# Second half of the first shared feed-forward moved behind its experts, with its weights loaded again; the load back of the experts' rows and the next attention's first image placed within it

## The chip, the cores and the metric

The kernel runs on one core of one Trainium2 chip. The metric is the device time of one execution in microseconds (us). Before the change it is 1887.76 us, the median of three runs (1886.02 to 1888.89).

## The reference, cut to what matters

Four images of 256 pixels with 512 channels go through four layers: an attention over the pixels of an image (L0), a scan of a 512x512 product over the rows of an image, forth and back (L1), and then two transformer-like layers on T = 1024 tokens of width 512 (four sequences of 256). The change touches the third layer's feed-forward and the beginning of the fourth:

```python
t = _to_tokens(x)
t = t + _L2_attn_ref(_ln_t(t), ...)                 # 16 heads, no mask
t = t + _L2_ffn_ref(_ln_t(t), ...)                  # below
t = t + _L3_attn_ref(_ln_t(t), ...)                 # own layernorms, 16 heads, causal, then a GELU feed-forward
t = t + _L3_ffn_ref(_ln_t(t), ...)                  # shared feed-forward + 4 of 16 experts

def _L2_ffn_ref(x, gate_w, base_gate_up, base_down, expert_gate_up, expert_down):   # I, E, K = 1024, 8, 2
    base_y = _silu_mul(x @ base_gate_up) @ base_down          # (512, 2048), (1024, 512)
    probs = softmax(xf @ gate_w)
    w, idx = top_k(probs, 2); w = w / w.sum()
    comb = zeros((n, 8)).at[arange(n)[:, None], idx].add(w)
    for e in range(8):
        y = _silu_mul(xf @ expert_gate_up[e]) @ expert_down[e]
        out = out + comb[:, e:e + 1] * y
    return out + base_y
```

## The kernel before, in words

The program holds five instruction streams, one for each engine (`pe`, `act`, `dve`, `pool` and `sp` in the code), which are written out by hand in program order and meet on semaphores. TensorE multiplies and transposes, ScalarE and VectorE move, split and combine, GpSimd does small integer work and the indirect DMAs, and SP does nothing but start direct DMAs, in the order in which they are written; an instruction whose wait has not come holds back all that stand behind it on its engine. So the order of work around the change is the order of the code on each engine.

Every fp32 product is made from parts. ScalarE copies an operand to a rounded form (the high part), VectorE subtracts that from the operand (the low part), and TensorE makes the three products high-high, high-low, low-high into one PSUM bank. A weight is therefore only usable after a copy of ScalarE and, behind it, a subtraction of VectorE.

The shared feed-forward of the third layer is `dense(2)`. It runs over two halves of 512 tokens, and in each over nf = 8 chunks of 128 of the 1024 hidden features. A chunk's up product (`up`, L675) is 24 matmuls for the gate and the up columns into two banks, which the activation and the product on VectorE turn into a hidden tile; the down product of the chunk before (`down`, L1003) is 12 matmuls that add into four banks for the 512 tokens. At the end of a half `sums_out` adds these four banks to the residual rows `R`. The chunk's weights are split just ahead: `up_high`/`up_low` (L1169, L1525; GU) and the down part (L1887; DN). The base weights (4 MB `in_base_gu`, 2 MB `in_base_d`) are loaded at the start of the program and stay in the upper half of `WAB`.

The first half also carries the routing: the norm's remaining tiles, the gate logits, the choice of two experts for a token (`choose`), and the places of the tokens in a list of 128-token tiles sorted by expert (`place`). GpSimd scatters the slots to device memory, SP reads them back as a table (L478, TBL), and VectorE makes the token numbers of the 23 tiles from it (`slot_tokens`, L1852).

`experts(2)` then runs over the tiles. GpSimd gathers a tile's 128 rows (L612, into SC), TensorE flips them (L679), they are split into parts, and the expert's up (L1068) and down (L1088) products follow; VectorE copies the result out (L1968) and GpSimd stores the rows by an indirect DMA to `ytok` (L623). SP loads each new expert's weights (L452 and L460, into WC), ahead of the products by the semaphores of the expert before.

After the last tile `load_back(2)` waits for all stores and reads the rows of `ytok` back in eight loads of 512 KB (L474). The fourth layer's `attention(3)` takes them in its `stats`: VectorE adds the two expert rows of each token, weighted, to `R` (`combine`, L1535), makes the statistics of the row (L1558, L1559), GpSimd the root, VectorE the normalised row (L1567, L1569), TensorE flips it (L679), ScalarE applies scale and shift and takes the high part (L1184, L1188), VectorE the low part (L1583). Then the projections of the first image start (`maps`, L675). Two tiles of 128 tokens make an image; the four images follow each other, and each image's `stats` stands within the image before. The attention's own four weights (1 MB each, `in_wq` to `in_wo`) are loaded into WC when the last expert's weights have been split, and their parts are made by L1413 (ScalarE, high) and L1543 (VectorE, low).

## Time and profile before

| what | value |
|---|---|
| median of the timed runs | 1887.76 us |
| the profiled execution's own time | 1883.66 us |
| its span in the trace | 1881.7 us |
| TensorE: busy on matmuls | 1737.3 us, 92% of the span, 9644 instructions |
| TensorE: busy on weight loads | 1438.8 us, 76% |
| VectorE busy | 1028.6 us, 55% |
| ScalarE busy | 703.5 us, 37% |
| GpSimd busy | 339.7 us, 18% |
| chain that ended last: TensorE's share | 70% |
| DMA | 174.11 MB, mean 93 GB/s |

The span is the time from the first to the last instruction in the trace, 2.0 us less than the device time of the same execution. Busy times are shares of the whole span, so they say nothing on one stage; the weight loads run beside the matmuls. The chain that ended last is the sequence of work that is found by going back from the last instruction, at each step to what released it.

### The profile page before, as it was taken

How to read it: one execution, taken by the hardware profiler on the slowest of the kernel's cores; microseconds unless marked ns; L12 is line 12 of the kernel's file. 1: busy time of each engine (PE TensorE's matmuls, PEld its weight loads, DVE VectorE, ACT ScalarE, POOL GpSimd, SP SyncE). 2: the span in 40 equal slices, each digit the busy share in tenths (PEclk: the TensorE clock that was granted, in tenths of full speed). 3: DMA queues.
4: the chain of work that ended last, by engine and by line, in shares of the span. 5: the costliest groups of instructions: out<-in, count | busy, mean ns of one | idle time of the engine just before them, and what ended most of it. 6: DMA issues, size and time to landing. Idle time of an engine off the chain costs nothing.

```text
span 1881.7 us, 31899 instructions
## 1 busy us (share of the span) xinstructions
PE 1737.3 (92%) x9644; PEld 1438.8 (76%) x9645; DVE 1028.6 (55%) x1830; ACT 703.5 (37%) x1490; POOL 339.7 (18%) x452
## 2 busy tenths in 40 slices
PE   8998999889989999999758897799998899999898
PEld 3998777667868888888646775688877788888787
DVE  2324577767445435556356667634467464656665
ACT  1410344433324424344232345444442243444433
POOL 0300100003001122223020001500005243433200
PEclk9999899989999999999978897899999999999899
DMA  8000000000213443544420003100330454556451
GB/s 338 0 1 0 1 1 1 18 29 1 90 43 129 164 167 117 206 157 166 175 83 1 1 1 135 45 1 12 107 112 1 116 190 139 172 188 212 157 184 40
DMA packets 77431, 174.11 MB, mean 93 GB/s; under 512 B 16257, under 2 KB 22561, under 8 KB 72737
## 3 DMA queue, kind: packets, MB, share of 16 engines
q1 hardware_dynamic: 66080, 141.45, 21.3%
q0 software_dynamic: 11264, 31.53, 4.9%
q8 instruction: 52, 0.85, 0.2%
q14 instruction: 35, 0.28, 0.1%
HBM read 150.87 MB, written 22.08 MB: 92 GB/s over the span
## 4 chain that ended last, share of the span: by engine, by line
PE 70%; DVE 11%; issue 3%; ACT 3%; DMA 2%; DVEq 1%; POOL 0%; SPq 0%; ACTq 0%; POOLq 0%
PE PS L675 24%; PE PS L1068 18%; PE PS L1088 9%; PE PS L1003 9%; PE PS L679 6%; PE PS L809 2%; PE PS L846 2%; DVE SC L1622 1%; DMA WC<-in_e_gu 1%; DVE WE L1935 1%; DVE mx L1611 1%; DVE stat L1494 1%; DVEq L401 0%; DVE R L1535 0%; DMA H<-in_e_d 0%
## 5 line engine op out<-in xcount | busy, mean ns | idle before, releaser
L1068 PE MATMUL PS<-WE,XE 128*128 128x512 f32 (+1 forms) x1944 | 399.3, 363 | 8.4 <-DVE WE L1935 7.3
L1068 PEld LDWEIGHTS PS<-WE,XE 128*128 128x128 f32 x1944 | 341.4, 191 | 50.9 <-issue 9.2
L675 PE MATMUL PS<-XH,GU 128*128 128x512 f32 x864 | 279.7, 392 | 7.9 <-DVE GU L1525 7.7
L1088 PE MATMUL PS<-WE,XE 128*128 128x512 f32 (+1 forms) x855 | 214.8, 403 | 12.6 <-DVE WE L1935 6.9
L679 PE MATMUL PS<-CST,SC 128*128 128x128 f32 (+2 forms) x1149 | 173.8, 288 | 49.3 <-DVE SC L1569 21.5
L1003 PE MATMUL PS<-DN,HID 128*128 128x512 f32 x840 | 205.8, 394 | 10.6 <-DVE HID L1907 8.4
L679 PEld LDWEIGHTS PS<-CST,SC 128*128 128x128 f32 (+2 forms) x1149 | 140.4, 147 | 85.7 <-issue 32.3
L675 PEld LDWEIGHTS PS<-XH,GU 128*128 128x128 f32 x864 | 163.2, 189 | 44.6 <-DVE GU L1525 9.4
L1088 PEld LDWEIGHTS PS<-WE,XE 128*128 128x128 f32 (+1 forms) x855 | 158.6, 191 | 46.3 <-DVE WE L1935 7.6
L1003 PEld LDWEIGHTS PS<-DN,HID 128*128 128x128 f32 x840 | 158.3, 190 | 45.4 <-DVE HID L1907 10.6
L1935 DVE TENSOR_TENSOR WE<-WC,WE 128x704 fp32r<-128x704 f32 (+1 forms) x112 | 162.5, 1490 | 53.1 <-ACT WE L1348 43.2
L675 PE MATMUL PS<-XL,GU 128*128 128x512 f32 x432 | 168.9, 391 | 0.0
L1210 ACT ACTIVATE SC<-PS,nm 128x256 f32<-128x256 f32 (+1 forms) x256 | 110.9, 448 | 97.2 <-DVE nm L1616 97.2
L1956 DVE TENSOR_TENSOR SC<-PS,SC 128x512 f32<-128x512 f32 (+1 forms) x81 | 47.4, 607 | 149.5 <-ACT SC L1364 148.2
L1364 ACT ACTIVATE SC<-PS 128x512 f32<-128x512 f32 (+1 forms) x81 | 40.8, 531 | 222.4 <-PE PS L1068 221.1
L1348 ACT ACTIVATE WE<-WC 128x704 fp32r<-128x704 f32 (+1 forms) x96 | 106.8, 1161 | 41.9 <-PE PS L1068 21.6
L733 PE MATMUL PS<-XT,WC 128*128 x960 | 111.4, 276 | 0.4 <-DVE XT L1481 0.3
L733 PEld LDWEIGHTS PS<-XT,WC 128*128 128x128 f32 x960 | 110.3, 192 | 1.6 <-issue 0.4
L1907 DVE TENSOR_TENSOR HID<-SC,HID 128x512 fp32r<-128x512 f32 x70 | 49.7, 710 | 93.8 <-ACT HID L1331 93.8
L675 PEld LDWEIGHTS PS<-XL,GU 128*128 128x128 f32 x432 | 81.7, 189 | 16.8
L622 POOL COPY gidx<-TBL 128x1 int32 (+1 forms) x60 | 25.5, 426 | 379.7 <-DVE SC L1968 379.7
L1968 DVE COPY SC<-PS 128x512 f32<-128x512 f32 x60 | 41.4, 690 | 90.6 <-PE PS L1088 90.5
(267 smaller groups left out, 2566.8 us busy)
## 6 DMA issues: line engine op xcount, KB each, us to landing
WC<-in_e_gu SPq DMA_DIRECT2D x16, 2048.0 KB, 8.4
WC<-in_e_gu SPq DMA_DIRECT2D x32, 704.0 KB, 4.3
WC<-in_e_d SPq DMA_DIRECT2D x16, 1024.0 KB, 7.2
H<-in_e_d SPq DMA_DIRECT2D x16, 512.0 KB
WAB<-in_fw SPq DMA_DIRECT2D x3, 2048.0 KB, 9.0
WAB<-in_base_gu SPq DMA_DIRECT2D x1, 4096.0 KB, 23.6
xrows<-SC SPq DMA_DIRECT2D x16, 256.0 KB, 2.0
WAB<-ytok SPq DMA_DIRECT2D x8, 512.0 KB, 7.6
```

The costliest lines, as they stand in the source:

```text
L675: last = nc.tensor.matmul(out, lhsT, rhs, start=n == 0, stop=n == len(pairs) - 1)
L679: return nc.tensor.transpose(out, src, ident if ident_ is None else ident_)
L733: mm = nc.tensor.matmul(PS[:, o, 0:B * WW], wc_1[:, k, P * o:P * o + P], XT5[:, k, :, bass.ds(h, 1), :], start=k == 0, stop=k == KC - 1, s ...
L1003: last = nc.tensor.matmul(PS[:, 4 + i, :], lhsT, rhs, start=f == 0 and n == 0, stop=f == nf - 1 and n == 2)
L1068: last = nc.tensor.matmul(PS[:, 2 * blk + part, 0:bw], lhsT, rhs, start=k == 0 and m == 0, stop=k == KC - 1 and m == 2)
L1088: last = nc.tensor.matmul(PS[:, 7, :], lhsT, rhs, start=m == 0 and p == 0, stop=m == 1 and p == len(pairs) - 1)
L1210: last = nc.scalar.activation(PR[:, n % 2, h, t, 0:w], score_banks(n)[:, h, PIX * t:PIX * t + w], ACT.Exp, bias=nm[:, c:c + 1], scale=SCAL ...
L1348: nc.scalar.activation(e_gu[l][0][:, 2 * h + k, :], e_in[l][h][:, k, :], ACT.Copy).then_inc(s[f"hi{h}"], 1)
L1907: v.tensor_tensor(hid_l[c % 2], hid[:, c % 2, :], hid_h[c % 2].bitcast(F32), ALU.subtract).then_inc(s["hl"], 1)
L1935: v.tensor_tensor(dst, full, high.bitcast(F32), ALU.subtract).then_inc(s[name], 1)
L1956: v.tensor_tensor(h_e[:, blk, 0:bw], PS[:, 2 * blk + 1, 0:bw], sg_e[:, blk, 0:bw], ALU.mult).then_inc(s["hh"], 1)
L1968: v.tensor_copy(ysb[:, u, :], PS[:, 7, :]).then_inc(s["ye"], 1)
```

## The change

The second half of `dense(2)` is made after the experts instead of ahead of them: the order of the program is `dense(2)` first half, `experts(2)`, `dense(2)` second half, `attention(3)`, on TensorE, ScalarE and VectorE alike. The token numbers are made in the last chunk of the first half. Because the experts' own weights and parts overwrite the base weights, these are loaded a second time: the gate and up weights into WC, the down weights into the lower half of WAB. The columns of the second half's tokens keep places of their own meanwhile (`XL2` in H), and some of the experts' parts get other places for it (`HL2`, `hT_h`, `hT_l`, `xgT_h`, `xgT_l`).

The load back is cut in two: four loads, then the attention's weights (now into WAB), then four more loads, each of which waits until a place of the first four has been used (`Y_PLACES` is 4 for this layer). The combines of all eight tiles stand in the second half's chunks 1, 2, 4 and 5 (counted from 0), two tiles in each. Chunk 3 carries the statistics and the normalised rows of the next attention's first image, chunk 6 the statistics of its second image. In the last chunk TensorE flips the first image's rows, ScalarE makes its columns and the high parts of the first two attention weights, and VectorE the low parts. The first projections of the attention use other PSUM banks (`FIRST_BANKS`), since four banks still hold the second half's sums.

```diff
-        base_gu, base_d = chunks(WAB[:, HALF:HALF + 8192]), chunks(WAB[:, HALF + 8192:2 * HALF], 8)
+
+        base_gu = [of.rearrange("p (k g n) -> p g k n", k=KC, g=2) for of in (WAB[:, HALF:HALF + 8192], WC[:, :])]
+        base_d = [chunks(of, 8) for of in (WAB[:, HALF + 8192:2 * HALF], WAB[:, 0:4096])]
...
-        yk = {2: [WAB[:, 1024 * t:1024 * t + 1024].rearrange("p (j n) -> p j n", j=K2) for t in range(NT)]}
+        yk = {2: [WAB[:, c:c + 1024].rearrange("p (j n) -> p j n", j=K2) for c in (20480, 21504, 22528, 23552)] * 2}
...
+            def stores_done(l):
                 for u in range(2):
                     sp.wait_ge(exp_[l][f"ys{u}"], table(sp, stores, u, 8 * NT3 + 32, 16))
                     sp.sem_inc(tick, 1)
+
+            def load_back(l, first, to):
+                k = EXP[l]["k"]
                 src = ytok[l][0:k * T, :].rearrange("(k n) c -> n k c", k=k)
-                for t in range(NT):
-                    if l == 3 and t >= Y_PLACES:
-
-                        sp.wait_ge(cmb["add"], HEAD + t - Y_PLACES + 1)
+                for t in range(first, to):
+                    if t >= Y_PLACES[l]:
+
+                        sp.wait_ge(cmb["add"], HEAD + NT * AT[l] + t - Y_PLACES[l] + 1)
                     sp.dma_start(yk[l][t], src[t * P:t * P + P, :, :]).then_inc(cmb[f"y{t // 2}"], 16)
...
             last = table(sp, ordi, NT2 - 1, E2 - 1)
             for name in ("lo0", "lo1", "dl"):
                 sp.wait_ge(exp_[2][name], HEAD + 2 * last + 2)
+            sp.wait_ge(ld_base, 32)
+            sp.dma_start(chunks(WC[:, :]), a["base_gu"].rearrange("(k p) n -> p k n", p=P)).then_inc(ld_base, 16)
+            last = table(sp, tiles, 0, NT2, 1)
+
+            sp.wait_ge(exp_[2]["gu"], HEAD + KC * last)
+            sp.sem_inc(tick, 1)
+            sp.wait_ge(ld_base, 48)
+            sp.dma_start(base_d[1], a["base_d"].rearrange("(k p) n -> p k n", p=P)).then_inc(ld_base, 16)
+            stores_done(2)
+            load_back(2, 0, 4)
             for n, w in enumerate(("wq3", "wk3", "wv3", "wo3")):
                 sp.dma_start(w_3[n], a[w].rearrange("(k p) n -> p k n", p=P)).then_inc(ld_a3[n // 2], 16)
-            last = table(sp, tiles, 0, NT2, 1)
-            load_back(2)
+            load_back(2, 4, NT)
...
+                        if l == 2 and half and f == nf - 1:
+
+                            pe.wait_ge(s["hm"], HEAD + c)
+                            att_rows(B, 0, 0)
+                            att_rows(B, 1, 1)
...
-                pe.wait_ge(ffn["ye"], HEAD + NT * NORM[l] + (8 if l == 2 else 4))
+                pe.wait_ge(ffn["ye"], HEAD + NT * NORM[l] + 4)
...
             attention(2)
-            dense(2, (0, 1))
+            dense(2, (0,))
             experts(2)
+            dense(2, (1,))
...
+                    if l == 2 and n == nf:
+                        act.wait_ge(ld_base, 64)
...
+                    if l == 2 and n == 2 * nf - 1:
+
+                        act.wait_ge(s["dl"], HEAD + c + 1)
+                        att_columns(3, B, 0, 0)
+                        att_columns(3, B, 1, 1)
+                        act.wait_ge(ld_a3[0], 32)
+                        for m in range(2):
+                            nc.scalar.activation(w3[0][m], w_3[m], ACT.Copy).then_inc(split["h"], 1)
...
-            dense(2, 0, 2 * FFN[2]["f"])
+            nf = FFN[2]["f"]
+            dense(2, 0, nf)
             experts(2)
-            for m in range(2):
-                act.wait_ge(ld_a3[0], 32)
-                nc.scalar.activation(w3[0][m], w_3[m], ACT.Copy).then_inc(split["h"], 1)
+            act.wait_ge(ld_base, 48)
+            up_high(2, nf)
+            dense(2, nf, 2 * nf)
...
-                        if n == (nf - 1 if l == 3 else 2 * nf - 2):
+                        if n == nf - 1:
                             slot_tokens(l)
+                    if l == 2 and n > nf:
+
+                        m = n - nf
+                        if m in (1, 2, 4, 5):
+                            for u in range(2):
+                                combine(2, (2 * m - 2 if m < 3 else 2 * m - 4) + u)
+                        if m == 3:
+                            att_stats(3, B, 0)
+                            att_stats(3, B, 1)
+                            att_norm(3, B, 0)
+                            att_norm(3, B, 1)
+                        if m == 6:
+                            att_stats(3, B + 1, 0)
+                            att_stats(3, B + 1, 1)
+                        if m == 7:
+                            att_columns_low(3, B, 0, 0)
+                            att_columns_low(3, B, 1, 1)
+                            low_weight(0)
+                            low_weight(1)
...
-            dense(2, 0, 2 * FFN[2]["f"])
+            dense(2, 0, FFN[2]["f"])
             experts(2)
+            dense(2, FFN[2]["f"], 2 * FFN[2]["f"])
```

Three places show how the order moves. The first is SP's queue behind the loop over the experts' tiles. Before, the attention's four weights come first and all eight loads of the experts' rows behind them (TENSOR_LOAD and ISA belong to a wait whose count is read from the table):

```order
L491 DMA WC<-in_wq 128x4x512
L491 DMA WC<-in_wk 128x4x512
L491 DMA WC<-in_wv 128x4x512
L491 DMA WC<-in_wo 128x4x512
...
L401 TENSOR_LOAD TBL
L401 ISA x2
L474 DMA WAB<-ytok 128x2x512 x8
L496 DMA OB<-in_fb 128x512
```

After the change the two reloads of the base weights lead, the rows come in two groups of four, and the attention's weights stand between them:

```order
L507 DMA WC<-in_base_gu 128x4x2048
...
L513 DMA WAB<-in_base_d 128x8x512
...
L416 TENSOR_LOAD TBL
L416 ISA x2
L490 DMA WAB<-ytok 128x2x512 x4
L517 DMA WAB<-in_wq 128x4x512
L517 DMA WAB<-in_wk 128x4x512
L517 DMA WAB<-in_wv 128x4x512
L517 DMA WAB<-in_wo 128x4x512
L490 DMA WAB<-ytok 128x2x512 x4
L521 DMA OB<-in_fb 128x512
```

Two loads are new, and the attention's weights moved from ahead of the rows to between them. The second place is VectorE at the end of the first feed-forward and the start of the experts. Before, the token numbers are made one chunk ahead of the end of the second half (L1887 to L1907 are the down weight's low part, the hidden product and its low part of one chunk, L1870 the sums, L1935 the experts' low parts):

```order
L1890 TENSOR_TENSOR SC<-PS,SC 128x512
L1907 TENSOR_TENSOR HID<-SC,HID 128x512
L1852 TENSOR_SCALAR token<-TBL 128x23
L1887 TENSOR_TENSOR DN<-WAB,DN 128x512
L1890 TENSOR_TENSOR SC<-PS,SC 128x512
L1907 TENSOR_TENSOR HID<-SC,HID 128x512
L1870 TENSOR_TENSOR R<-PS,R 128x512 x4
...
L1935 TENSOR_TENSOR XE<-PS,XE 128x512
L1935 TENSOR_TENSOR WE<-WC,WE 128x2048 x4
```

After the change they are made behind the last chunk of the first half, right ahead of the sums:

```order
L1946 TENSOR_TENSOR DN<-WAB,DN 128x512
L1949 TENSOR_TENSOR SC<-PS,SC 128x512
L1966 TENSOR_TENSOR HID<-SC,HID 128x512
L1911 TENSOR_SCALAR token<-TBL 128x23
L1929 TENSOR_TENSOR R<-PS,R 128x512 x4
...
L2013 TENSOR_TENSOR XE<-PS,XE 128x512
L2013 TENSOR_TENSOR WE<-WC,WE 128x2048 x4
```

So the token numbers and the experts' first instructions now stand at the end of the half in which the slots are scattered. The third place is VectorE between the last expert and the first projection of the attention. Before, behind the low parts of two attention weights (WL) and the last results (SC), it is the combines, statistics and normalised rows of the first image:

```order
L1543 TENSOR_TENSOR WL_56<-WC,WHQK_58 128x2048 x2
...
L1968 COPY SC<-PS 128x512
...
L1535 SCALAR_TENSOR_TENSOR R<-WAB,wk,R 128x512 x2
L1558 BN_STATS stat<-R 128x6
L1559 BN_AGGR mv<-stat 128x2
L1567 TENSOR_SCALAR H<-R,mv,rstd 128x512
L1569 TENSOR_SCALAR SC<-R,mv,rstd 128x512
...
L1583 TENSOR_TENSOR XNL_61<-WAB,XNH_60 128x4x128 x2
```

After the change the statistics and normalised rows of that image stand in the second half's chunk 3, between a hidden tile's low part and the low part of the weights of chunk 5 (GU):

```order
L1966 TENSOR_TENSOR HID<-SC,HID 128x512
L1606 BN_STATS stat<-R 128x6
L1607 BN_AGGR mv<-stat 128x2
...
L1616 TENSOR_SCALAR H<-R,mv,rstd 128x512
L1618 TENSOR_SCALAR SC<-R,mv,rstd 128x512
L1616 TENSOR_SCALAR H<-R,mv,rstd 128x512
L1618 TENSOR_SCALAR SC<-R,mv,rstd 128x512
L1582 TENSOR_TENSOR GU<-WC,GU 128x1024
```

and its last chunk ends with the columns' low parts, two attention weights and the sums:

```order
L1966 TENSOR_TENSOR HID<-SC,HID 128x512
L1626 TENSOR_TENSOR XNL_60<-WAB,XNH_59 128x4x128 x2
L1599 TENSOR_TENSOR WL_57<-WAB,WH_56 128x2048 x2
L1929 TENSOR_TENSOR R<-PS,R 128x512 x4
L1660 COPY XT<-PS 128x512
```

So the chain from the combines to the flipped rows has moved into the chunks, and the low parts of the columns and of two weights stand directly ahead of the first projection.

## Rows read from the trace of the kernel before

**Rows 1.** Waits of TensorE: instruction waiting <- releaser: total us, times, longest.
```profile
PE PS L679 <- DVE SC L1569: 21.5, 3, 17.3
```

**Rows 2.** Chain of waits, 905 to 1010 us: start, duration, engine and line.
```profile
924.82 7.32 PE PS L1088 x24
...
943.53 0.71 DVE stat L1558
...
951.71 0.47 DVE SC L1569
...
953.38 1.51 ACT WAB L1184 x4
...
955.57 0.70 DVE XNL L1583
956.32 10.17 PE PS L675 x72
...
978.40 0.94 PE PS L679 x6
```

**Rows 3.** The same chain around the first experts' start.
```profile
492.40 5.44 PE PS L675 x24
...
541.44 3.03 PE PS L1003 x12
...
547.03 0.67 PE PS L679 x4
...
552.59 12.96 PE PS L1068 x48
```

**Rows 4.** Timeline of SP, VectorE and GpSimd: start, duration, instruction, [wait before].
```profile
475.57 0.37 SPq L478 DMA_DIRECT2D TBL<-slot_dst  x1
...
478.77 1.70 SPq L452 DMA_DIRECT2D WC<-in_e_gu  x2
...
500.84 1.23 DVE L1525 TENSOR_TENSOR GU<-WAB,GU 128x1024 fp32r<-128x1024 f32 x1 [0.26 <-ACT GU L1169]
...
533.14 0.17 DVE L1852 TENSOR_SCALAR token<-TBL 128x23 int32<-128x23 int32 x1
...
535.14 1.02 POOL L612 DMA_INDIRECT SC<-xrows,gidx  x1 [0.51 <-POOL gidx L611]
...
911.15 0.39 SPq L491 DMA_DIRECT2D WC<-in_wq  x1
```

**Rows 5.** The gathers' line, 530 to 930 us: issue in ns, then landing.
```profile
L612 POOL DMA_INDIRECT SC<-xrows,gidx x21: 972/988/2240, 535.1 to 874.3; - x21
...
DMA to landing us min/median/max: 3.2/6.7/8.8
```

**Rows 6.** DMA issues: count, KB of each, median us from issue to landing.
```profile
WC<-in_e_gu SPq DMA_DIRECT2D x16, 2048.0 KB, 8.4
...
WAB<-in_base_gu SPq DMA_DIRECT2D x1, 4096.0 KB, 23.6
...
WAB<-in_base_d SPq DMA_DIRECT2D x1, 2048.0 KB, 27.8
...
TBL<-slot_dst SPq DMA_DIRECT2D x1, 11.5 KB, 4.4
...
SC<-xrows,gidx POOLq DMA_INDIRECT x60, 3.7
```

**Rows 7.** Timeline, parts of the attention's weights under the last experts.
```profile
923.65 3.71 ACT L1413 ACTIVATE WHQK<-WC 128x2048 fp32r<-128x2048 f32 x2
...
925.59 4.50 DVE L1543 TENSOR_TENSOR WL<-WC,WHQK 128x2048 fp32r<-128x2048 f32 x2 [0.99 <-ACT WHQK L1413]
```

**Rows 8.** Timeline within the next attention's first image.
```profile
1014.44 1.53 DVE L1535 SCALAR_TENSOR_TENSOR R<-WAB,wk,R 128x512 f32<-128x512 f32 x2
...
1017.54 0.69 PE L679 MATMUL PS<-CST,WAB 128*128 128x128 f32 x2 [3.55 <-DVE WAB L1631]
```

**Rows 9.** Windows of 10 us: length, busy PE PEld DVE ACT POOL, clock, DMA, GB/s.
```profile
920.00:930.00 10.00, 7.82 (x32) 6.22 (x31) 6.39 (x5) 4.68 (x4) 1.17 (x2) 0.83 0.50 185
```

More of the change, by code:

```diff
@@ L242, in build, with x_low @@
         xh, xl = chunks(XH[:, :]), chunks(XL[:, :])
+        xl2 = XL2[:, :].rearrange("p (b k n) -> p k b n", b=2, k=KC)
+        def x_low(l, k, half):
+            return xl2[:, k, :, :] if l == 2 and half else xl[:, k, 512 * half:512 * half + 512]
         gu_h, gu_l = ([GU[:, 2048 * u + 1024 * m:2048 * u + 1024 * m + 1024].rearrange("p (g k n) -> p g k n", g=2, k=KC)
@@ L752, in parted, with att_rows @@
                 return [(high[0], high[1]), (high[0], low[1]), (low[0], high[1])]
+            def att_rows(b, t, bank):
+                pe.wait_ge(att["xn"], HEAD + 2 * b + t + 1)
+                for k in range(KC):
+                    last = flip(PS[:, bank, P * k:P * k + P], xn[:, t, P * k:P * k + P])
+                last.then_inc(att["tp"], 1)
             def attention(l):
@@ L766, in attention @@
                     pe.wait_ge(made, 4)
-                def rows_flip(b, t, bank):
-                    pe.wait_ge(s["xn"], HEAD + 2 * b + t + 1)
-                    for k in range(KC):
-                        last = flip(PS[:, bank, P * k:P * k + P], xn[:, t, P * k:P * k + P])
-                    last.then_inc(s["tp"], 1)
                 def maps(b, name, i, bank):
@@ L1218, in context_high @@
                     nc.scalar.activation(cth[:, g, :], A["full"][g % 2], ACT.Copy).then_inc(s["ch"], 1)
[L1220 to L1222 removed]
+                if l == 2:
+                    columns(b0, 0, 0)
+                    columns(b0, 1, 1)
+                else:
                     act.wait_ge(ld_a3[1], 32)
[L1225 to L1227 removed]
+                    for m in (2, 3):
+                        nc.scalar.activation(w3[0][m], w_3[m], ACT.Copy).then_inc(split["h"], 1)
+                keys_out(b0, 0, FIRST_BANKS[l][1])
                 exps(b0, 0)
[L1229 removed]
+                keys_out(b0, 1, FIRST_BANKS[l][3])
                 for b in range(b0, b0 + B):
@@ L1511, in norm_low @@
                 at = slice(P * n, P * n + P)
-                v.tensor_tensor(xl[:, :, at], full, xh[:, :, at].bitcast(F32), ALU.subtract).then_inc(lnp["low"], 1)
+                to = xl2[:, :, n // 2 - 2, P * (n % 2):P * (n % 2) + P] if l == 2 and n >= 4 else xl[:, :, at]
+                v.tensor_tensor(to, full, xh[:, :, at].bitcast(F32), ALU.subtract).then_inc(lnp["low"], 1)
             def gate_parts(l):
@@ L1543, in low_weight, with row, att_stats, att_norm @@
                 v.tensor_tensor(w3[1][m], w_3[m], w3[0][m].bitcast(F32), ALU.subtract).then_inc(split["l"], 1)
+            def row(img, t, of):
+                return of[:, 2 * img + t, :]
+            def att_stats(l, b, t):
+                s, b0 = att, B * AT[l]
+                own(v.bn_stats(stat[:, :], row(b - b0, t, R)))
+                v.bn_aggr(mv[:, t, :], stat[:, :]).then_inc(s["var"], 1)
+                dve.wait_ge(s["var"], HEAD + 2 * b + t + 1)
+            def att_norm(l, b, t):
+                s, b0 = att, B * AT[l]
+                img = b - b0
+                dve.wait_ge(s["rstd"], HEAD + 2 * b + t + 1)
+                dve.wait_ge(s["tp"], HEAD + 2 * b)
+                if l == 3:
+                    v.tensor_scalar(row(img, t, HR), row(img, t, R), mv[:, t, 0:1], rstd[:, t:t + 1], ALU.subtract, ALU.mult)
+                r = rstd if l == 2 else rstd2
+                v.tensor_scalar(xn[:, t, :], row(img, t, R), mv[:, t, 0:1], r[:, t:t + 1], ALU.subtract, ALU.mult).then_inc(s["xn"], 1)
+            def att_columns_low(l, b, t, bank):
+                s, A = att, ATT[l]
+                xnh, xnl = A["xn"]
+                dve.wait_ge(s["xh"], HEAD + 2 * b + t + 1)
+                q = slice(P * t, P * t + P)
+                src = A["xf"][:, :, q] if l == 3 else chunks(PS[:, bank, :])
+                v.tensor_tensor(xnl[:, :, q], src, xnh[:, :, q].bitcast(F32), ALU.subtract).then_inc(s["xl"], 1)
             def attention(l):
```

221 lines of the change are left out of this document (100 added, 121 removed).

## Prediction, with its whole working

> **What bounds the kernel now.** The time is a chain of TensorE work with a few holes in it, so I looked for the holes first and for their causes second. The list of waits by engine puts one wait of TensorE far above all others: 17.3 us, on VectorE's normalised row of the second attention's first image [rows 1]. The chain of work around that place tells the story in order of time. The last down product of the first experts starts at 924.82 and ends 7.32 later, at 932.1. The next projection, 72 matmuls, begins at 956.32. That is a hole of 24.2 us, in which the experts' rows are stored, loaded back, combined, normalised, flipped and split, one after the other, with TensorE doing eight transposes [rows 2]. At 978.40 it reaches the first transposes of the softmax weights, so the start of this attention costs 22.1 us behind the hole [rows 2].
>
> A second, smaller hole stands ahead of the experts. The shared feed-forward's last down product ends at 541.44 + 3.03 = 544.5, the first token tile is flipped at 547.03 and the first expert product starts at 552.59: 8.1 us [rows 3]. Here everything the experts need (slots, gathered rows, weights) has been lying ready for a long time, because the routing ends about when the first half does [rows 4] and a whole second half of some 65 us stood behind it. The reader is to see that the change takes this cover away and puts it at the other hole.
>
> **The change, term by term.** A chunk of the feed-forward is 24 matmuls in 5.44 us [rows 3] and a down product of half as many of the same shape, 2.72 by the same rate: 8.16 us, eight of them 65.3 us. This work moves as it is; only what stands at its two ends changes.
>
> *A: the hole ahead of the experts.* Without the second half the dense products end at 544.5 - 65.3 = 479.2. The slot table is read by SP at 475.57, after the last scatter has landed [rows 4], and takes 4.4 us [rows 6], so VectorE makes the tokens at 480.0, now with nothing else to do. From that instruction to the issue of the first gather it was 535.14 - 533.14 = 2.0 us [rows 4], so the gather goes out at 482.0. How long it takes is the open size. Among the first experts' 21 gathers, which run beside weights, the fastest took 3.2 us, the median 6.7, the slowest 8.8 [rows 5]; the median over all 60 is 3.7 [rows 6]. At 482.0 the first expert's 4 MB of weights, issued at 478.77 [rows 4], are on the way, so I take the middle of 6.7 and 8.8, 7.75: landing at 489.7. From the flip to the first product it took 552.59 - 547.03 = 5.56 [rows 3], so TensorE starts at 495.3, a hole of 16.1 instead of 8.1. Term: **+8.0**, with 3.2 us +3.5 and with 8.8 us +9.1. The Trainium skill, "DMA: Bandwidth & Descriptors", section "Issuing engines are not separate DMA queues", says that DMAs started from SP and from GpSimd share the same 16 engines and interleave. This speaks against the change: by it the weights on SP's queue slow the gather on GpSimd's, as the 6.7 us shows, and the sum is the one I use; by the median of all gathers it would be 4.1 us better.
>
> *B: the hole behind the experts.* The reloads come first. The gate and up weights are issued where the attention's weights were, at 911.15 [rows 4]. A 2 MB expert load takes 8.4 us [rows 6], so 4 MB take at most two of these: 928. The conversions of the first chunk (1.2 on VectorE [rows 4], about as much on ScalarE) end by 930.4, under the expert product that ends at 932.1. The down weights follow, 8.4 more: 936.5, while their first use comes only after two up products, at 943. So the reloads cost nothing; without that cover each microsecond of lateness is one of TensorE. On SP's queue the attention's own four weights now stand behind both reloads, the wait for the stores and half of the load back, so they leave near 940 instead of 911; 4 MB are there by 957, and ScalarE wants them after 1000. The load back goes out where it did; before, its first rows were combined by 943.5 [rows 2], and now they are wanted about 13.7 us after 932.1, behind the second chunk's 2 x 5.44 and its hidden tile. The combines sit in four chunks, four of 0.75 each (half of 1.53 [rows 8]), 3 us where VectorE has more than that to spare: nothing.
>
> The fourth chunk carries the statistics and normalisation of the first image. From the first statistics to the last normalised row it took 951.71 + 0.47 - 943.53 = 8.65 us, mostly GpSimd's roots, with VectorE waiting in line [rows 2]. What is queued behind is the conversion of the next weights. In the trace this runs 3.0 us after an up product has ended (492.40 + 5.44 and 500.84 [rows 3, 4]), lasts 1.2, and its product starts 2.72 + 5.44 + 2.72 = 10.9 after that end: slack 6.65. So 2.0 us of stall. In the last chunk TensorE flips two tiles (1.1) and makes two down products; it is free 6.5 us after the last up product. ScalarE, done with the chunk about 2.3 after it, makes the two column tiles at 955.57 - 953.38 = 2.2 each [rows 2], then one weight copy, 3.71 / 2, and VectorE its low part, 4.50 / 2 [rows 7]: 10.8. These weight copies stood under the experts' last product; now they are late, and TensorE waits 4.3 us. The hole of 24.2 becomes 1.1 + 2.0 + 4.3 = 7.4. Term: **-16.8**, from -12 (stall and tail each twice as long) to -20 (neither the stall nor a part of the tail).
>
> *C: from the first projection to the first softmax transposes.* 22.1 us remain mostly products. Two combines of 1.53 and the second image's statistics leave VectorE there: between 0 and -3.1, I take **-1.0**, as most of the stretch is TensorE's own.
>
> *D: the combines inside the first two images.* Each image has two pairs of 1.53 in consecutive units. VectorE has no gap there, and TensorE then waits 3.55 us for it [rows 8]. Removing 3.06 per image gives between 0 and -6.1; the wait is larger than what is removed, so I go near the upper end: **-5.0**.
>
> Sum: 8.0 - 16.8 - 1.0 - 5.0 = -14.8. The profiled execution took 1883.66 and would take 1868.9; the median of the timed runs is 1887.76, 4.1 above it, so the forecast is **1873.0 us**. A measurement of this kernel tells about 0.2% (3.8 us) from no change.
>
> **The rivals.**
>
> *The reloads are late (slower).* At launch the same two loads took 23.6 and 27.8 us [rows 6]. If they did so here, the first would land at 934.8 and the second, which waits for it, at 962.6. The first up product would start some 5 us late, and the first down product, its hidden tile behind ScalarE's wait for the down weights, at 966 instead of 948, 18 more: -14.8 + 23 = +8.2, 1896. It decides from a landing of the down weights near 954. Against it: at launch both stood behind all the other first loads, and the experts' loads of the same rows take 8.4. Chance 0.07.
>
> *The hole only moves.* If gather, slots and weights together came 15 us later than in A, nothing is left: 1888. Nothing in the trace is that slow; 0.05.
>
> *The gather is not slowed.* A is +3.5 to +4.0 and the time 1869. The bulk of the weights is one long queue and the gather only 256 KB; 0.15.
>
> *The combines were never on the path.* VectorE would be as late for other reasons (reductions, copies), D is nothing, 1878. The 3.55 us wait speaks against it; 0.15.
>
> *The clock.* After a wait of 2.2 us, 24 matmuls took 7.32 [rows 2] instead of 5.44, 1.9 more, and the granted clock of that stretch was 0.83, between the two levels of 1.2 and 2.4 GHz [rows 9]. If both holes of the changed kernel are each followed by such a group and a half more than now, that is 5.6: 1879. The holes of before were followed by slow matmuls too, which is why I give it 0.10. The Trainium skill, "TensorE: Matmul & The Clock Gate", section "HAM oscillation — how this bites in real kernels", says that waits between groups of matmuls put TensorE back to the lower clock and that each such group then starts slow; by this rule a longer hole ahead of the experts and the new short one are this rival, and the 7.32 agrees.
>
> **How the numbers follow.** The forecast itself has 0.48; with 0.15, 0.15 and 0.10 for the rivals that stay faster, faster has 0.88, no change 0.05, slower 0.07. With every term at its best the sum is 3.5 - 20 - 3.1 - 6.1 = -26, with every one at its worst 9.1 - 12 = -3. Both ends at once are unlikely: from 1863 to 1882 I expect 8 of 10.
>
> **What would show it.** A: the first expert product about 16 us after the last dense one, a gather landing 6 to 9 us after its issue. B: the second half's first up product following the last expert product at once; a stall of some 2 us before the sixth up product; some 4 us ahead of the first projection. D: TensorE's two waits of 3.55 shrinking to about a half. Wrong would be a wait of ScalarE for a reloaded weight, a gather beyond 9 us, or a wait for the rows loaded back inside the second half.

## The result and the profile after

The changed kernel takes 1866.58 us (median of 4 runs, 1866.04 to 1867.06), the kernel before 1887.81 in the same measurement. The ratio is 0.9888 with a 95% interval of 0.9871 to 0.9906: 21.2 us faster. The forecast was 1873.0, the range 1863 to 1882.

The profiled execution after has a span of 1865.2 us, 16.5 less than the one before. TensorE is busy 5 us less with the same 9644 matmuls, so the rest of the gain, some 11 us, is idle time. This is the first part of its page, busy time, share of the span and instructions:

```profile
span 1865.2 us, 31909 instructions
...
PE 1732.1 (93%) x9644; PEld 1433.5 (77%) x9645; DVE 1028.5 (55%) x1830; ACT 703.1 (38%) x1490; POOL 342.7 (18%) x452
```

**Ahead of the experts** the chain of waits (start, duration, what) answers to [rows 3] and [rows 4] (L704 is the transpose, L1107 and L1127 the experts' up and down products, L700 and L1037 the products that were L675 and L1003):

```profile
471.74 7.44 DMA slot_dst<-choice,H
...
479.20 4.34 DMA TBL<-slot_dst
...
483.56 0.19 DVE token L1911
...
485.56 6.80 DMA SC<-xrows,gidx
...
492.50 1.10 PE PS L704 x4
...
496.05 2.30 DVE WE L2013
...
498.49 13.47 PE PS L1107 x48
```

The last dense product ends at 480.4 (474.40 + 5.98 in TensorE's timeline). From there everything is one chain: the last scatter's landing, the table, the gather, the flip, the split of the first weights. The hole is 18.1 us instead of 8.1.

**Behind the experts** the second half's first up product follows the last expert product at once. The chain and TensorE's timeline (in brackets the wait ahead of an instruction and what ended it):

```profile
878.61 10.88 PE PS L700 x48
...
945.47 1.90 ACT WH L1388
...
947.40 2.30 DVE WL L1599
...
949.84 10.34 PE PS L700 x72
```

```profile
917.37 0.50 PE L700 MATMUL PS<-XH,GU 128*128 128x512 f32 x1 [0.69 <-DVE GU L1582]
...
949.84 0.36 PE L700 MATMUL PS<-XNH,WH 128*128 128x256 f32 x1 [4.05 <-DVE WL L1599]
```

The first projection comes 71.2 us after the first up product, of which 65.3 are the second half's own work: 5.9 us are left of the 24.2 in [rows 2]. They are the two flips (0.9), the wait behind the normalised rows (0.7), slower matmuls right behind that wait (0.3) and the wait for the first weight's low part (4.05).

**Within the next attention's first two images** the window runs from the first image's first reciprocal of the softmax sums to the third image's. The columns are length, then busy time and instructions of PE, PEld, DVE, ACT and POOL, then the granted clock of TensorE as a share of full speed (1.00 is 2.4 GHz, 0.50 the lower level of 1.2 GHz; a value between them is a mean), then DMA share and GB/s. Before and after:

```profile
987.03:1096.99 109.96, 96.60 (x708) 76.21 (x708) 71.00 (x164) 41.21 (x164) 8.85 (x28) 0.88 0.00 1
```

```profile
979.89:1077.53 97.64, 89.27 (x708) 69.75 (x708) 65.17 (x157) 41.17 (x164) 8.85 (x28) 0.96 0.00 1
```

VectorE has lost 5.8 us of work here, and the stretch 12.3. TensorE's idle time fell by 5.0, from 13.4 to 8.4, and the same 708 matmuls took 7.3 us less, at a granted clock of 0.96 instead of 0.88.

Not all of this belongs to the combines. An image's heads are worked on two at a time (a unit), with a reciprocal after every second unit. From the first to the second reciprocal (the expectations below call this the first pair of units) there is no combine in either program, and the same 82 matmuls took 15.17 us before and 12.96 after. The rest of the stretch, where the combines stood, is this before and after:

```profile
1002.20:1096.99 94.79, 82.47 (x629) 65.64 (x626) 64.38 (x148) 35.63 (x139) 8.85 (x28) 0.93 0.00 1
```

```profile
992.85:1077.53 84.68, 77.35 (x629) 60.95 (x626) 58.55 (x141) 35.60 (x139) 8.85 (x28) 1.00 0.00 1
```

So 10.1 of the 12.3 us lie there, 5.0 of idle time and 5.1 of slower matmuls. The wait of [rows 8] is now 1.04 us:

```profile
1005.67 0.44 PE L704 MATMUL PS<-CST,WAB 128*128 128x128 f32 x2 [1.04 <-DVE WAB L1698]
```

The two profiles step by step (us): up to the dense products' end +1.2, hole ahead of the experts +10.0, experts +0.6, hole behind them -18.3, from the first projection to the first reciprocal -0.7 (30.71 to 30.05), the two images -12.3, the rest +3.0. Together -16.5.

The first and the last of these are no work of the change. In the other profiles of this study the first down product starts between 421.8 and 424.5, and from the third image to the end it is 784.3 to 788.0 us where the computation is whole.

### The profile page after: what moved, and what is told of

It is laid out like the page before. It is cut to its first block, busy times and chain, and to the rows that moved or that the text cites. A ratio compares the mean times of both kernels' runs of the same rounds, so it can differ in the third digit from the quotient of the medians.

```text
span 1865.2 us, 31909 instructions
## 1 busy us (share of the span) xinstructions
PE 1732.1 (93%) x9644; PEld 1433.5 (77%) x9645; DVE 1028.5 (55%) x1830; ACT 703.1 (38%) x1490; POOL 342.7 (18%) x452
## 4 chain that ended last, share of the span: by engine, by line
PE 66%; DVE 10%; issue 4%; DMA 3%; ACT 3%; POOL 3%; DVEq 1%; SPq 0%; POOLq 0%; ACTq 0%
PE PS L700 21%; PE PS L1107 18%; PE PS L1127 9%; PE PS L1037 7%; PE PS L704 6%; POOL slot_dst L628 2%; PE PS L834 2%; PE PS L871 2%; DMA SC<-xrows,gidx 1%; DVE WE L2013 1%; DVE SC L1689 1%; DMA WC<-in_e_gu 1%; DVEq L416 1%; DMA slot_dst<-choice,H 1%; DMA TBL<-slot_dst 1%
## 5 line engine op out<-in xcount | busy, mean ns | idle before, releaser
L1107 PE MATMUL PS<-WE,XE 128*128 128x512 f32 (+1 forms) x1944 | 399.8, 363 | 8.4 <-DVE WE L2013 7.3
L1107 PEld LDWEIGHTS PS<-WE,XE 128*128 128x128 f32 x1944 | 341.7, 191 | 51.1 <-issue 8.8
L700 PE MATMUL PS<-XH,GU 128*128 128x512 f32 x864 | 279.1, 392 | 8.6 <-DVE GU L1582 8.4
L1037 PE MATMUL PS<-DN,HID 128*128 128x512 f32 x840 | 205.7, 395 | 10.6 <-DVE HID L1966 8.4
L1127 PE MATMUL PS<-WE,XE 128*128 128x512 f32 (+1 forms) x687 | 201.0, 407 | 13.3 <-DVE WE L2013 7.3
L704 PE MATMUL PS<-CST,SC 128*128 128x128 f32 (+2 forms) x1149 | 173.6, 287 | 41.7 <-DMA SC<-xrows,gidx 18.8
L704 PEld LDWEIGHTS PS<-CST,SC 128*128 128x128 f32 (+2 forms) x1149 | 140.5, 147 | 76.9 <-issue 32.1
L700 PEld LDWEIGHTS PS<-XH,GU 128*128 128x128 f32 x864 | 162.9, 188 | 45.4 <-DVE GU L1582 10.5
L1037 PEld LDWEIGHTS PS<-DN,HID 128*128 128x128 f32 x840 | 158.2, 190 | 45.4 <-DVE HID L1966 10.6
L700 PE MATMUL PS<-XL,GU 128*128 128x512 f32 x432 | 168.5, 390 | 0.0
L1127 PEld LDWEIGHTS PS<-WE,XE 128*128 128x128 f32 (+1 forms) x687 | 127.2, 192 | 40.4 <-DVE WE L2013 8.0
L700 PEld LDWEIGHTS PS<-XL,GU 128*128 128x128 f32 x432 | 81.5, 189 | 16.7
```

Source lines behind the costliest of these rows:

```text
L700: last = nc.tensor.matmul(out, lhsT, rhs, start=n == 0, stop=n == len(pairs) - 1)
L704: return nc.tensor.transpose(out, src, ident if ident_ is None else ident_)
L1037: last = nc.tensor.matmul(PS[:, 4 + i, :], lhsT, rhs, start=f == 0 and n == 0, stop=f == nf - 1 and n == 2)
L1107: last = nc.tensor.matmul(PS[:, 2 * blk + part, 0:bw], lhsT, rhs, start=k == 0 and m == 0, stop=k == KC - 1 and m == 2)
L1127: last = nc.tensor.matmul(PS[:, 7, :], lhsT, rhs, start=m == 0 and p == 0, stop=m == 1 and p == len(pairs) - 1)
```

## The experiments

Times are medians of the timed runs; changes are against 1866.6 (after) or the median of before measured beside the run (1886.8 to 1888.5).

**1. Before, profiled again.** No edit.

> The kernel before, once more and unchanged, for a second profile. In the two profiles the stretch from the third image's first pair of sums to the end of the program was 784.7 us before (1096.99 to 1881.7) and 787.7 after (1077.53 to 1865.2), 3.0 longer, though no line of it was changed. Theory: that is chance between executions, and this profile shows a stretch nearer to 787.7 and a span near 1885. Rival: the change cost 3 us there (places, banks), and this profile shows 784.7 within 0.5 again.

Measured: 1883.09, span 1881.2, last stretch 784.8. The theory as put falls: before shows the same length twice, as the rival had it. But the whole program with edits elsewhere showed 784.3 to 788.0, so the 3 us are not the change's either: 784.3 in the changed kernel with more additions, 788.0 in the one with earlier weight copies, both with the changed places and banks. The two images' stretch was 108.0 here instead of 110.0. The difference lies in the first pair of units, 12.93 us at a granted clock of 0.69 instead of 15.17 at 0.57; the rest of the stretch was 95.1 and 94.8. So two executions of one program differ by 2.2 us in that pair.

**2. Before without four combines.**

```diff
-                    if l == 3:
+                    if l == 3 and b - b0 < 2:
                         combine(2, b - b0, b - b0, t)
```

> The kernel before, leaving out the addition of the experts' rows for the third and fourth image (the four combines that stand inside the attention's first and second image). After the change these two images together took 12.3 us less, twice the 6.1 of the combines themselves. Theory: the combines alone do that, in part their own time, in part TensorE's slower clock behind each wait: 1875.5 us, the span of these two images 97.6 instead of 110.0, granted clock 1.00 there. Rival 1: the combines give back at most their own 6.1 and the rest comes from something else in the change (other banks, other places): 1881.7 or more. Rival 2: they were never on the path: 1887.8.

Measured: 1885.54, ratio 0.9992 (0.9983 to 1.0001). By the total the theory would be dead, but the trace says otherwise. The two images took 97.61 us at the clock of the changed kernel:

```profile
990.90:1088.51 97.61, 89.25 (x708) 69.75 (x708) 65.11 (x157) 41.16 (x164) 8.86 (x28) 0.96 0.00 1
```

What the program lost again lies in the next layer. Leaving out rows changes its inputs and so its routing. The expert up products of that stretch, before and here:

```profile
L1068 PE MATMUL PS<-WE,XE x936: 317/322/655, 1490.7 to 1770.2; 128*128 128x352 f32 x188
```

```profile
L1068 PE MATMUL PS<-WE,XE x960: 317/322/657, 1484.0 to 1773.2; 128*128 128x352 f32 x192
```

One token tile more: the experts took 302.2 us (1483.96 to 1786.11) instead of 291.3 (1490.67 to 1782.01). The run was badly designed for its total; the next one repairs that.

**3. Before with these combines made earlier, nothing left out.**

```diff
                 values_out(b0, 1, 5)
+                if l == 3:
+                    for img in (2, 3):
+                        combine(2, img, img, 0)
+                        combine(2, img, img, 1)
```

(and the edit of experiment 2)

> The kernel before with the four combines of the third and fourth image made ahead of the attention's first pair of heads instead of within its first and second image; nothing is left out this time, so that the next layer's routing stays as it is. Theory (within these images the four combines, 6.1 us, cost 12.3 from the first image's first pair of sums to the third's): this stretch is 97.6 instead of 107.7 to 110.0 us, and in the stretch ahead of it they lengthen the start by 3 to 6.1, so that 4 to 9 us are gained: 1879 to 1884. Rival: the stretch shrinks by the combines' own 6.1 and the start grows by as much: 1888.

Measured: 1874.95, ratio 0.9944 (0.9930 to 0.9958), 11.9 us less than before, more than I expected.

```profile
989.91:1086.25 96.34, 87.99 (x703) 68.53 (x701) 65.01 (x156) 41.16 (x164) 8.86 (x28) 0.96 0.01 1
```

Without the first pair of units the stretch is 84.65 us, as in the changed kernel (84.68) and against 94.8 and 95.1 in the two profiles of before. So the place of the combines by itself makes these 10 us, and this single edit of before brings more than half of the change's gain. At their new place (980.4 to 986.6) the combines lie beside the flips, scale and shift of the second image's rows, where VectorE has time to spare: from the last expert product to the first reciprocal it is 57.7 us instead of 54.9 and 56.3 in the two profiles of before.

**4. After with additions put back.**

```diff
+                if l == 3 and b - b0 >= 2:
+                    at = row(b - b0, t, R)
+                    for j in range(2):
+                        own(v.scalar_tensor_tensor(at, at, 0.0, at, ALU.mult, ALU.add))
                 own(v.bn_stats(stat[:, :], row(b - b0, t, R)))
```

> The changed kernel with two operations of VectorE more ahead of each of the four statistics of the third and fourth image, of the same kind and size as the combines (each adds zero times a row to the row, so the values stay). Theory that the combines within the first two images cost twice their own time: 1866.6 + 12.3 = 1878.9, and windows with a granted clock below 1.00 in these images again. Rival: only their own time or less: 1872.7 or below.

Measured: 1868.99 (1867.5 to 1873.2), only 2.4 more; by the total this is the rival's range (1872.7 or below), not the theory's 1878.9. The stretch grew by 7.6:

```profile
977.61:1082.88 105.27, 92.39 (x708) 72.75 (x708) 70.45 (x164) 41.16 (x164) 8.84 (x28) 0.93 0.00 1
```

So the price is again above the 5.3 us that VectorE gained in work, with the clock down to 0.93, though less than the 12.3 of before (without the first pair of units it is 92.2 instead of 84.7, 7.5 more, against 10.1). This execution had an early start and a short end (2.3 and 3.4 us less than the profile after), which hides the rest; whether the total of 2.4 has another cause stays open.

**5. After with an uncovered reload.**

```diff
+            sp.wait_ge(exp_[2]["du"], HEAD + 2 * all_tiles)
             sp.wait_ge(ld_base, 32)
...
```

> The changed kernel with the first reload (gate and up weights of the base) held back until the last expert's down product is done, so that nothing covers it. It then leaves at about 878.7 instead of 857.7 and lands 12.4 later, 891; two conversions of about 1.1 each stand behind it, so the second half's first up product starts near 893.4 instead of 878.6. Theory (each microsecond of lateness is one of TensorE, all else keeps its cover): 14.8 more, 1881.4. Rival: the combines, the statistics and the first image also slip against the chunks, since the rows are loaded back later too, 3 to 10 more: 1884 to 1891. Rival: the loads run faster alone, 8 to 10 us: 1877 to 1879.

Measured: 1881.47, 14.9 more. The load left at 876.78, took 12.3, and TensorE waited:

```profile
891.55 0.77 PE L699 MATMUL PS<-XH,GU 128*128 128x512 f32 x1 [14.87 <-issue]
```

So without its cover the reload's lateness became a wait of TensorE. That wait is not the whole price: the 48 matmuls behind it took 13.57 us at a granted clock of 0.81, instead of 10.88 at 1.00. Nothing slipped behind them, as from the first up product to the first projection it is 73.9 us instead of 71.2, the same 2.7. Elsewhere this execution was shorter than the profile after, by 1.6 us in the last expert product (5.75 instead of 7.34) for one, so how the timed runs' 14.9 divide is not shown. In the changed kernel the reload left at 857.65 and landed at 870.1, 8 us ahead of the first product that needs it.

**6 and 7. After with the first expert's weights issued ahead of the slot table, and then also split first.**

```diff
             store_rows(2, 0, NT)
+            sp.wait_ge(rou["tid"], HEAD + 1)
+            gate_up_in(2, table(sp, tei, 0, E2 - 1), 0)
             slots_in(2)
```

(the loop issues them for later experts alone; in 7 `columns(0)` stands behind the splits on ScalarE and VectorE)

> The changed kernel with the first expert's gate and up weights issued as soon as the routing has named the expert, ahead of the slot table on SP's queue, so that they have landed when the first gather goes out. In three profiles of the changed program the first gather took 6.8 us or more with these weights on their way. Theory (the weights slow it): the gather takes 3.2 to 3.7, the first flip comes 3.1 to 3.6 earlier, what follows it stays (6.0 from the flip to the first expert product), 1863.2. Rival: the gather is as slow alone, 6.8, and the time stays at 1866.6. Rival: the weights now slow the scatters that are still going out, the slot table comes later by as much, 1866.6 or above.

> The same, and the first expert's weights are split ahead of the first tile's columns on ScalarE and VectorE (7.3 us on ScalarE, 8.9 on VectorE, from the end of the dense products at 480.4), which then happens while the slot table and the gather are under way. Theory (both the gather and the splits behind it set the start of the experts): the first product waits for the gather, the flip (1.1) and the columns (0.6 and 0.7) alone, near 491.3 instead of 498.5: 7.2 less, 1859.4. Rival: the splits end later than the gather (near 490.5 on VectorE) and the columns stand behind them: 492.5, 1860.6. Rival: only the gather counts, as the run before: 1863.2.

Measured: 1869.78 and 1873.91, 3.2 and 7.3 more. For 6 the rival with the slowed scatters was right; for 7 none of the three came. The chain of 6 shows both sides:

```profile
471.13 15.31 DMA slot_dst<-choice,H
...
492.74 3.34 DMA SC<-xrows,gidx
```

The gather, now without weights beside it, took 3.34 us instead of 6.80, so the weights had slowed it. But the last scatter took 15.3 instead of 7.4. All scatters' times to landing, after and in run 7:

```profile
DMA to landing us min/median/max: 5.1/6.4/7.4
```

```profile
DMA to landing us min/median/max: 4.8/13.0/17.5
```

The weights suffered too: 31.4 us at worst in run 7 instead of 12.9 in the changed kernel, so that ScalarE waited 7.3 us for them ahead of the columns. Run 7 has another fault: VectorE makes the token numbers ahead of the splits, so it waited 16.06 us for the slot table, and its low parts, 8.9 us, began only at 497.1, behind the sums. They set the first product at 506.6. So VectorE's splits were not made while the table was under way, as the expectation assumed they would be.

**8. After with half of the weights held back.** SP waits for the first gather ahead of the second 2 MB; the first quarter is split ahead of the columns.

```diff
                             if h and l == 2:
+                                sp.wait_ge(s["xg0"], 16)
                                 sp.wait_ge(s["dl"], HEAD + 2 * o)
```

> The changed kernel with the first expert's second 2 MB of gate and up weights held until the first gather has landed, and the first quarter of the weights split ahead of the first tile's columns. No weights are on the queues while the scatters go out, and 2 MB instead of 4 beside the gather. Theory: the gather takes about 5 us instead of 6.8; the first 2 MB land near 489.7 as before and their first quarter is split by 493.9 instead of 498.4, the columns follow by 494.6: 3.8 less, 1862.8. Rival: the held half lands so late (near 498) that TensorE waits for the third quarter, and only 0 to 2 remain: 1865 to 1866.6. Rival: the gather is as slow beside 2 MB, and the columns set the start: 2 less.

Measured: 1859.87 (ratio to before 0.9862, 0.9847 to 0.9877), 6.7 less than after. The start is now set by the first weights:

```profile
480.45 8.17 DMA WC<-in_e_gu
...
488.64 1.92 ACT WE L1404
...
490.58 2.29 DVE WE L2020
...
492.88 0.61 DVE XE L2020
...
493.53 13.65 PE PS L1108 x48
```

The dense products ended at 479.5, the hole is 14.0 instead of 18.1. Against the profile after the hole explains 4 of the 6.7 us; against the five other profiles with this start unedited (16.6 to 17.2) it is about 3. The rest is not explained by it.

**9. After with the attention's first weights copied earlier.**

```diff
+                    if l == 2 and n == 2 * nf - 1:
+                        act.wait_ge(ffn["wl"], HEAD + c + 1)
+                        act.wait_ge(ld_a3[0], 32)
+                        for m in range(2):
+                            nc.scalar.activation(w3[0][m], w_3[m], ACT.Copy).then_inc(split["h"], 1)
                     act.wait_ge(s["g"], HEAD + c + 1)
```

(the copies behind the columns are dropped; VectorE makes the first low part behind this chunk's down weight and the second ahead of the columns' low parts)

> The changed kernel with the copies of the next attention's first two weights (ScalarE, 3.7 us together) moved ahead of the last chunk's activation, and VectorE's low parts (4.5) one ahead of that chunk's hidden product and one ahead of the columns' low parts. Theory (the tail ahead of the first projection is the columns and then these weights, TensorE waits 4.0 for the first low part and 1.8 for the columns): the wait of 4.0 goes, the columns' low part ends some 0 to 0.7 later: 3.3 to 4.0 less, 1862.9. Rival: the last chunk's hidden tile slips behind the moved work by as much as 2 us, 1865. Rival: the first projection then waits for the second weight, 1866.6.

Measured: 1863.43 (1857.4 to 1867.5), 3.2 less, with a wide spread. The wait of 4.05 is gone, as this row shows:

```profile
945.64 0.35 PE L700 MATMUL PS<-XNH,WH 128*128 128x256 f32 x1 [0.61 <-issue]
```

In its profile 2.5 us are lost again in the attention's first pair of units: these 82 matmuls took 15.45 us at a clock of 0.55, against 12.96 at 0.69 in the profile after.

```profile
974.22:989.67 15.45, 14.41 (x82) 10.86 (x82) 6.61 (x18) 5.58 (x25) 0.00 (x0) 0.55 0.01 2
```

```profile
979.89:992.85 12.96, 11.92 (x82) 8.80 (x82) 6.62 (x17) 5.57 (x25) 0.00 (x0) 0.69 0.01 2
```

TensorE's idle time is 1.04 in both. Before shows both values too (15.17 and 12.93 in its two profiles), so the loss is not shown to come from the edit.

**10. After with the normalised rows one chunk later.**

```diff
+                        if m == 4:
                             att_norm(3, B, 0)
                             att_norm(3, B, 1)
```

> The changed kernel with the two normalised rows of the first image made one chunk later than their statistics, so that VectorE does not wait in line for GpSimd's roots ahead of the next weights' low part. Theory (TensorE's wait of 2.9 us for that low part comes from this): the wait goes, 1863.7. Rival: the later chunk has two combines as well (3.0 us) and slips itself, so that 1 to 3 us come back: 1865 to 1866.6.

Measured: 1866.23 (1862.5 to 1867.2), no change that can be told. I had read the wait of 2.9 us out of the list of waits, where it is the longest of that line in the whole program; the row at 917.37 has 0.69. The second half became 1.0 shorter.

**11 and 12. Both edits at the second half's end, and all that gained.** In 11 the normalised rows stand in the chunk without combines (`m == 6`), beside the edit of 9; 12 adds the edit of 8.

> The changed kernel with both edits at the second half's end: the copies of the first two attention weights ahead of the last chunk's activation, as in the run before, and the first image's normalised rows two chunks later than in the run that moved them by one, in the chunk that has no combines. Moved by one chunk they left 1.05 of 2.1 us of stall in the second half. Theory: the second half takes 65.3 from its first up product to its last down product instead of 67.4, and the weights give 4.9 to the first pair of sums as they did alone: 7 less, 1859.6 (2.5 may go back to a clock that is granted later in the first pair of units). Rival: the later rows hold up the last chunk's low parts, 1 to 2 back: 1861 to 1862.

> The changed kernel with the three edits that gained: half of the first expert's weights held until the first gather has landed and their first quarter split ahead of the columns (alone 1859.9, 6.7 less), the attention's first weights copied ahead of the last chunk's activation and the first image's normalised rows in the chunk without combines (together 1861.9, 4.7 less). They stand at different ends of the experts. Theory: they add, 11.4 less, 1855.2. Rival: each gain has in it one and the same chance of the clock in the attention's first units (2.5 us), 1857.7.

Measured: 1861.85 for 11 (4.7 less), within the rival's range. The rival's cause, late low parts, does not show: TensorE waits only 0.97 us ahead of the first projection. The second half took 66.2 us, as in run 10; what is left above 65.3 is the two flips' 0.9, which the theory had taken for a stall. For 12 it was 1857.86 (1852.0 to 1860.1; ratio to before 0.9841, 0.9821 to 0.9860). 12 beats both kernels, 8.7 us below the change. It came out at the rival's 1857.7 and not at the theory's 1855.2, but the spread of 8 us does not separate the two.

## Why the prediction came out as it did

The sign, the range and the mechanism of the two holes held. Of the sizes, D was off by more than its whole forecast, A and B by 2.0 and 1.5 in opposite directions, and one addition behind the sum did not hold. That the profiles' -16.5 came near the sum of -14.8 is in part luck: D gave 7.3 more than forecast, while A (2.0), the experts (0.6) and the two stretches that are no work of the change (1.2 and 3.0) took 6.8 of it back.

*A, the hole ahead of the experts: +8.0 forecast, +10.0 in the profile after* and +8.5 to +9.1 in five other profiles with this start unedited (holes of 16.6 to 17.2 us). The gather was 6.8, less than my 7.75. Too small was what stands ahead: the last scatter landed later against the dense products, so the table was read 1.2 us ahead of their end (479.20 against 480.4), not 3.6. I took the time of the table's read from before and moved only the work behind it. That time was one execution's: the last scatter took 5.0 us from issue to the table's read in that profile, 6.1 in the second one of before, 6.0 to 6.7 in the five others and 7.44 here. The flip to the first product was 6.0 instead of 5.6, and the first 48 products took 13.47 instead of 12.96.

*The rivals.* That the hole only moves was not the case (10.0 more ahead, 18.3 less behind). Of the 5.6 us of the clock rival some 0.7 came: the 48 products behind the first hole took 13.47 instead of 12.96, and the 72 matmuls behind the second 10.34 instead of 10.17. "The combines were never on the path" fell by run 3, and "the gather is not slowed" by run 6: 3.34 us without weights, 6.80 with them. The Trainium skill, "DMA: Bandwidth & Descriptors", section "Issuing engines are not separate DMA queues", says that transfers of SP and GpSimd interleave on the same engines; the trace agrees in both directions, scatters of 13.0 instead of 6.4 and weights of 31.4 instead of 12.9.

*B, the hole behind the experts: -16.8 forecast, -18.3 measured.* The reloads cost nothing: 12.4 and 10.6 us, the down weights there at 880.7 for a first down product at 889.3. ScalarE waited 8.67 for them. I had named a wait of ScalarE for a reloaded weight as a sign of being wrong; it came, and did no harm, as the first down product stood a whole up product behind it. No wait for the rows loaded back came. The late-reload rival was not the case; its 23 us were not tested, as run 5 uncovers the first reload alone. The tail was 4.05 (forecast 4.3), the stall 0.7 (forecast 2.0), as the statistics and normalised rows took 7.7 us and not 8.65.

*C: -1.0 forecast.* To the first softmax transposes, the forecast's end, it is 21.0 us instead of 22.1; to the first reciprocal, as in the steps above, -0.7. The second profile of before has 23.4 for the 22.1, so executions of one program differ by more than this term.

*D, the combines inside the first two images: -5.0 forecast, -12.3 measured between the two profiles,* 10.1 of it where the combines stood and 2.2 in the first pair of units, which took 11.7 to 15.8 us over all profiles of this study. This is the step that failed in size. I bounded it by VectorE's own 6.1 us, as if a wait cost its own length. TensorE's idle time did fall by 5.0: its four waits for the copy behind a reciprocal came to 8.4 us with the combines there and to 3.4 without them, in run 3 as in the changed kernel. But the waits left the matmuls at a lower clock as well: without the first pair of units 82.5 us for 629 matmuls at 0.93, 77.4 at 1.00. Run 3 shows that the place of the combines does it, in the kernel before and with nothing else changed. I had priced the clock behind the two holes, as a loss, and not here, where the waits are short (3.6 us at most). The Trainium skill, "TensorE: Matmul & The Clock Gate", section "HAM oscillation — how this bites in real kernels", describes waits for a DMA between groups of matmuls, after each of which the next group starts at the lower clock. The trace agrees in kind, with shorter waits and for VectorE instead of a DMA: the matmuls of this stretch took 5.1 us more with them.

*The step from the profile to the timed runs.* I added 4.1 us, by which the median of before lay above its profiled execution. After the change the profiled execution (1867.06) is not below its runs at all. So the profiles' 16.5 and the runs' 21.2 differ by 4.7. Both profiles of before (1883.66 and 1883.09) lie at the low end of its runs (1883.2 to 1894.8 over all measurements). Why its timed runs are longer no trace shows: this stays open.

## What to carry to other kernels

Price a wait of TensorE with the matmuls behind it: take busy time and granted clock of the same matmuls in a stretch with and one without the wait, and do not stop at the wait's length. Take them from more than one profile, as executions of one program can differ (here by 2.2 us in one pair of units). Work of another engine that has no slack is worth moving to a place that has some; here four combines moved by themselves gave 11.9 us. Where a cover is taken away, follow the whole chain that it covered, and before a load is moved ahead, look at what small transfers are on their way then. A run that leaves out work can change what a later, data-dependent stage does: read it by its stretch, not by its total.

## What was not expected of the hardware

- 4 MB of weights and sixteen scatters of 128 four-byte words (8 KB in all) on their way together slow each other: the scatters' median to landing went from 6.4 to 13.0 us, the slower 2 MB of the weights from 12.9 to 31.4.
- The same 82 matmuls with the same 1.04 us of idle time took 12.96 us in one program and 15.45 in another, at clocks of 0.69 and 0.55; two executions of one program showed 15.17 and 12.93. What decides when the clock rises again there stays open.
